# Waiting for landed row transfers before each group of a quarter, on GpSimd

## The diff under test

Ahead of a group in the pairs' slots, if part of its quarter has been sent, POOL waits until the semaphore that the quarter's transfers raise shows all of those as landed. The first group of a quarter has no such wait, and the first two quarters, sent from other slots, have none.

```diff
             sent = [0]
 
+            def landed():
+
+                quarter, rows = divmod(sent[0], 2 * BT)
+                if rows and sent[0] < 2 * T:
+                    pool.wait_ge(rows_out[quarter], 16 * rows)
+
             def scatter(n):
...
                 if slot in share:
                     pool.wait_ge(xt_mm, min(slot - PAIR0 + 1, NP))
+                    if share[slot][0]:
+                        landed()
                     scatter(share[slot][0])
                     results(share[slot][1])
```

## What the kernel has to compute

```python
def _L1_ffn_ref(hidden_states, W_A, W_B, W_up, W_down):
    gate_hidden = jnp.einsum('nh,erh->ner', x, W_A)
    scores = jnp.sqrt(jnp.sum(gate_hidden * gate_hidden, axis=-1))
    topk_scores, topk_idx = jax.lax.top_k(scores, K)        # K = 2
    topk_w = jax.nn.softmax(topk_scores, axis=-1)
    ...
    g = jnp.einsum('ner,efr->nef', gate_hidden, W_B)
    up = jnp.einsum('nh,efh->nef', x, W_up)
    y = jnp.einsum('nef,ehf->neh', jax.nn.silu(g) * up, W_down)
    out = jnp.einsum('neh,ne->nh', y, w_full)

x = L0_attn_u
xn = _layernorm(x, axis=-1)
x = x + _L0_attn_ref(xn, ...) + _L0_ffn_ref(xn, ...)
xn = _layernorm(x, axis=-1)
x = x + _L1_attn_ref(xn, ...) + _L1_ffn_ref(xn, ...)
return x
```

## Where the time went without the edit

| | before |
|---|---|
| time, median of 3 runs | 623.23 us |
| profiled execution, its own time | 623.46 us |
| its span | 621.6 us |
| PE busy | 562.1 us (90%) |
| DVE busy | 446.7 us (72%) |
| POOL busy | 298.1 us (48%) |
| L856 POOL, row transfers to the experts' lists | 64, 64.2 us busy, mean 1002 ns |
| L871 POOL, transfers of results | 71, 68.3 us busy, mean 962 ns |

### Profiler output for the unedited kernel

How to read it: one execution, slowest core, us unless ns; L and a number is a source line. 1 busy time by engine, 2 the same in 40 slices (tenths; PEclk the granted TensorE clock), 3 DMA queues, 4 the chain that set the end, 5 groups by cost and what they waited for, 6 DMA issues and landing times.

```text
span 621.6 us, 10568 instructions
## 1 busy us (share of the span) xinstructions
PE 562.1 (90%) x3218; PEld 466.0 (75%) x3218; DVE 446.7 (72%) x1199; ACT 301.9 (49%) x558; POOL 298.1 (48%) x268
## 2 busy tenths in 40 slices
PE   5899999999989898999999999999778988999970
PEld 3879986576768676878888887887456777888860
DVE  6858998909931497235364998998878889767783
ACT  4470336764413443144457755775675753444430
POOL 5620030004561365236434355886837677777650
PEclk9999999999989999899999999999999989999995
DMA  7351030410030430223322222310412223333626
GB/s 219 139 220 52 2 135 18 84 43 1 1 137 0 160 133 1 68 78 85 100 71 69 72 81 70 102 54 22 147 43 81 82 63 106 92 91 91 222 73 228
DMA packets 48381, 54.94 MB, mean 88 GB/s; under 512 B 7029, under 2 KB 40374, under 8 KB 47271
## 3 DMA queue, kind: packets, MB, share of 16 engines
q1 hardware_dynamic: 43542, 42.99, 22.0%
q0 software_dynamic: 4320, 8.99, 4.2%
q10 hardware_dynamic: 466, 2.31, 1.7%
HBM read 36.22 MB, written 15.94 MB: 84 GB/s over the span
## 4 chain that ended last, share of the span: by engine, by line
PE 33%; DVE 11%; issue 7%; POOL 6%; ACT 5%; DMA 2%; SPq 1%; POOLq 0%; ACTq 0%; DVEq 0%
PE banks L1758 5%; PE banks L1760 4%; PE banks L1759 4%; PE banks L1964 3%; PE banks L2115 3%; PE banks L1878 2%; DMA arena<-result_rows 2%; POOL expert_rows L856 2%; POOL arena L886 2%; PE banks L2100 2%; PE banks L1870 2%; PE banks L1891 1%; PE banks L1892 1%; PE banks L2135 1%; DVE arena L1581 1%
## 5 line engine op out<-in xcount | busy, mean ns | idle before, releaser
L820 POOL TENSOR_TENSOR arena<-arena 128x512 f32<-128x512 f32 x32 | 40.8, 1275 | 86.1 <-DVE arena L1427 86.1
L871 POOL DMA_INDIRECT result_rows<-arena x71 | 68.3, 962 | 27.2 <-issue 17.9
L856 POOL DMA_INDIRECT expert_rows<-arena x64 | 64.2, 1002 | 27.0 <-issue 17.1
L886 POOL TENSOR_TENSOR arena<-arena 128x512 f32<-128x512 f32 x32 | 42.4, 1325 | 68.2 <-DVE arena L1581 68.1
L1581 DVE TENSOR_TENSOR arena<-banks,arena 128x512 f32<-128x512 f32 x48 | 33.1, 689 | 42.5 <-PE banks L1760 33.5
L1964 PEld LDWEIGHTS banks<-arena 128*128 128x128 f32 x384 | 48.8, 191 | 6.9 <-POOL arena L886 2.8
L1964 PE MATMUL banks<-arena 128*128 128x128 f32 x384 | 51.6, 277 | 1.8 <-DVE arena L1581 1.1
L1870 PE MATMUL banks<-arena 128*128 128x512 f32 x96 | 50.5, 608 | 2.4 <-DVE arena L1427 1.1
L1878 PEld LDWEIGHTS banks<-arena 128*128 128x128 f32 x256 | 33.7, 195 | 19.0 <-POOL arena L820 14.4
L1145 ACT ACTIVATE arena<-banks 128x512 f32<-128x512 f32 x48 | 28.8, 599 | 35.0 <-PE banks L1760 30.3
L976 ACT ACTIVATE arena<-banks 128x512 f32<-128x512 f32 x48 | 28.7, 597 | 34.2 <-PE banks L1846 34.2
(11 more groups left out here) (281 smaller groups left out, 1633.0 us busy)
## 6 DMA issues: line engine op xcount, KB each, us to landing
arena<-expert_weights SPq DMA_DIRECT2D x64, 128.0 KB, 3.3
arena<-expert_rows SPq DMA_DIRECT2D x71, 66.0 KB
arena<-in_x SPq DMA_DIRECT2D x8, 512.0 KB, 6.5
arena<-result_rows SPq DMA_DIRECT2D x8, 512.0 KB, 6.3
arena<-in_dft_f SPq DMA_DIRECT2D x1, 2048.0 KB, 9.1
normed_hi<-xnt_hi SPq DMA_DIRECT2D x1, 2048.0 KB, 6.6
normed_lo<-xnt_lo SPq DMA_DIRECT2D x1, 2048.0 KB, 11.0
arena<-in_dft_i SPq DMA_DIRECT2D x1, 2048.0 KB, 7.8
```

Source lines behind the costliest of these rows:

```text
L820: nc.gpsimd.tensor_tensor(out=T1[:, q % 3, :], in0=T1[:, q % 3, :], in1=T2[:, q % 2, :], op=ALU.add).then_inc(y_in, 1)
L856: pool.indirect_dma_start(out=xrows, out_offset=bass.IndirectOffsetOnAxis(ap=SLOT[:, k, t:t + 1], axis=0), in_=XNF[:, t, :], in_offset=Non ...
L871: pool.indirect_dma_start(out=yrows, out_offset=bass.IndirectOffsetOnAxis(ap=DEST[:, i, n:n + 1], axis=0), in_=YB[:, i % YBUFS, n, :], in_ ...
L886: nc.gpsimd.tensor_tensor(out=AM0[slot % 2], in0=AM0[slot % 2], in1=WB0[:, m, :], op=ALU.mult).then_inc(weighted, 1)
```

## On the chip

Slower: a run takes 3.2% more time than it did.

The kernel with the change takes 641.05 us (median of 10 runs, 637.18 to 646.86) against 621.06 us for the kernel before in the same set of runs: ratio 1.0318, 95% interval 1.0283 to 1.0353, so 20 us more. The profiled execution has a span of 641.5 us, 19.9 us over the one shown of before. In the new file the lines of POOL's transfers moved: L862 sends rows (L856 before), L877 sends results (L871 before), L2079 turns a pair's rows (L2071 before).

The account below looks back on a forecast made before the run. POOL's backlogged in-order queue was taken to bound the last quarter's just-in-time rows: 6.2 - 3.2 = 3.0 us plus 6.2 us made 9.2, less 1 for closing gaps, +8 us: 631.3 us, 8 times in 10 between 627.5 and 634.3.

Parts of the forecast that it names:

- by way of the last quarter's rows: SyncE's load of the last quarter's first pair: waits for all 16 transfers, so slower by over 0.5% had chance 0.90.
- just in time: Last quarter's rows land at 531.3, are loaded at 532.13, turned at 535.90; TensorE loses what POOL loses before 529.
- The price of a wait: Between POOL's groups: a 1.26 us step becomes 2.3 us plus 0.1 to 0.3 us, 1.1 to 1.3 us each.
- The slack ahead of the third quarter's follow-up: POOL's idle 3.24 us ahead of L843 absorbs part of that quarter's 6.2 us, so 3.0 us go on.
- One microsecond taken off for gaps that close: After the late loads and result transfers: 1 us off the 9.2 us for gaps that close later, giving +8 us.
- 9.2: Lateness in us of the loads at 532.13: 3.0 from the third quarter plus 6.2 from the last, nearly all TensorE's.
- The other side: At POOL's waits: landings mostly over when a successor is due, waits nearly free, 623.3 us; within 0.5% had chance 0.07.

## Review

### Why the prediction was wrong in size and right in mechanism

**The main cause.** The ten waits make POOL, an in-order queue of row transfers, take 21 us longer to send the rows of the two quarters, and TensorE depends on the last of these transfers. With the waits the third quarter's 16 transfers took 29.75 us instead of 19.16 and the last quarter's 29.97 us instead of 19.61; the first pair that needs the last quarter's rows was loaded at 551.17 us instead of 532.13, and TensorE stood still 14.30 us for it. For the pair ahead it had been only 4.2 us later than in the kernel before (536.71 against 532.47 us). When the waits were replaced by an operation that keeps POOL as long (3.09 us from transfer to transfer, 3.06 us with a wait), the kernel took 638.3 us against 622.2, ratio 1.0272: most of the measured 1.0318 comes from POOL's time alone.

**Slower, and by way of the last quarter's rows: right.** The prediction said that the load of the last quarter's rows was just in time and that TensorE would lose what POOL lost. One wait in that quarter alone took 1.3 us more of it and 1.8 us more of the kernel (ratio 1.0029, 1.0001 to 1.0056); five waits there took 9.7 us more of the quarter and 14.4 us of the kernel (ratio 1.0231, 1.0178 to 1.0285). One reading on the way was off and nothing hangs on it: the second block of the first pair's rows is loaded 1.43 us after the first (532.13 and 533.56), not about 1.2.

**The price of a wait: the step that failed.** It was put at 1.1 to 1.3 us, from 2.3 us to the landing and 0.1 to 0.3 us to start again. An ordinary wait cost 1.79 us, as the restart took 0.73 us after the wait was over. The error was to take the 0.30 us between two transfers for the most that POOL needs after a wait. Ten times 0.55 us is 5.5 us of the miss. What fills the 0.73 us is not shown: after an operation of its own that POOL also waited for, the next transfer started 0.29 us later. The Trainium skill, page "DMA: Bandwidth & Descriptors", section "Anatomy of one DMA — SWDGE (gpsimd) path", puts the fixed part of such a transfer at about 2.0 us, most of it the receipt of the write, plus the bytes at 436 GB/s; for 128 rows of 528 bytes that is an estimate of 2.2 us. The trace agrees with 2.28 us, so the landing was sized well and the restart was not.

**A median used for a thing with a tail.** Most landings took 2.3 us, but the view of the row transfers before gives a maximum of 3.4 us, and after 4.4 us. Without waits a late landing in the middle of a quarter costs nothing. With them two of the ten steps took 4.39 and 5.16 us instead of 3.05, so 1.3 and 2.1 us more: 3.4 us, and none of it was in the sum. The kernel that kept POOL busy with power operations instead of waits had a landing of 4.0 us and did not wait for it; its transfers of the two quarters took 18.4 us more than before in all, against 20.9 us with the waits. Its ratio, 1.0272 against 1.0318, points the same way, but the two intervals overlap.

**The slack ahead of the third quarter's follow-up: right in kind.** The prediction took 3.2 us off for a pause of POOL ahead of its power operation. One wait in the third quarter alone left the time as it was (ratio 1.0014, 0.998 to 1.0049) and shrank the pause from 3.24 to 1.20 us. With five waits there 10.6 us were lost and 2.5 us given back; alone they took 7.9 us more of the kernel.

**One microsecond taken off for gaps that close: not found.** Past the stall, time was added instead. From the turning of the last quarter's first pair (pair 20) to that of pair 22 the kernel before took 7.49 us and the kernel after 8.91: 1.4 us, while TensorE ran at a granted clock of 0.53 after 14.30 us of standing still, against 1.00. That is its lower level, 1.2 GHz; the Trainium skill, page "TensorE: Matmul & The Clock Gate", Part 1, says the same of an array that has been idle, and the trace agrees: with one wait, and 0.82 us of standing still, the clock stayed at 1.00. The clock is 1.3 of the 1.4 us: the first pair took 4.92 us instead of 3.62 although TensorE had no idle time in it, and its matmuls for the gate and up weights followed each other every 0.43 us instead of every 0.23; the next pair took 3.99 instead of 3.87. With waits in the last quarter only, a stall of 9.38 us was followed by a granted clock of 0.50 and cost the first pair 2.3 us (5.91 instead of 3.62).

**The sum, measured.** Third quarter +10.6, given back -2.5, last quarter +10.4, from its last transfer to the turning -0.35: 18.1 us, where 9.2 stood. The 5.5 us of the restarts and the 3.4 us of the long landings make up these 8.9; the smaller differences cancel. With +1.4 after the stall, -0.2 to the end and 0.6 us that were there before the first of the waits, it is the 19.9 us between the two profiled spans. The range of 627.5 to 634.3 us was drawn around one price for the wait, and missed by what that price left out.

**The other side fell.** The prediction left a small chance to waits that are nearly free, because the landings would mostly be over when the next group is due. That did not happen in any of the ten cases: POOL is behind from the third quarter on, so each group was ready to go when the one before had just been sent.

**What stays open.** VectorE waited 12.96 us for a result buffer, until 553.39, and TensorE for its rows until 554.59. Both go back to POOL, which sent no results until its late row transfers were out; that the rows ended last is read from the trace, and how far the time would have fallen with earlier rows alone was not tried. Nor was a wait on the group before the last, which would mostly be met at once.

### What to carry to other kernels

A wait for a transfer's landing, put into an engine that sends transfers back to back, costs the landing and the restart, less the step that it replaces: here 2.28 + 0.04 + 0.73 - 1.26 = 1.79 us each. The restart could not be read from the gap between two transfers that run without a wait. Price such waits with the maximum of the landing as well as its median, since each one passes its own tail on. Then look for the last consumer of the queue: where it is just in time the delay counts in full, and where the engine pauses anyway it counts only beyond the pause.

### What was not expected of the hardware

- POOL needs 0.73 us from a met wait to the start of the next indirect transfer, each of the four times that the chain of waits shows it whole, though only 0.30 us lie between two transfers in a row. After an operation of its own that it waited for, the gap was 0.29 us.
- Landings of the same transfer of 128 rows vary from 2.3 to 4.4 us. In both kernels with waits in the third quarter the first of them met a long one (steps of 4.39 and 4.90 us). The longest of the kernel after fell while SyncE sent its stores of zeros to the same lists, the other did not; the cause is not known.
- TensorE's granted clock was down to 0.53 in the 4 us after a stall of 14.30 us and back at 1.00 in the next 4 us. It was 0.68 from 540 to 544 with waits in the third quarter only, after a stall of 3.05 us up to 539.73. The price for the pair behind the stall did not grow with the stall: 1.3 us after 14.30 us, 1.9 us after 12.96 us (547.69 to 553.23 in the kernel with the power operations), 2.3 us after 9.38 us.
